# A fused two-layer sequence kernel: the attention's output projection in another bank, and its router and query steps one step apart

## What was changed

The output projection writes columns 384 to 512 of psS1 instead of psX, and is issued ahead of the scores of each tile's last block, which then wait for it; VectorE's addition of the inputs moves ahead in its step, and the next scores in that bank wait for it. The transpose of x1, its copy, the router, the gate and the counting move to later steps, the counting into the next tile, and the loop is 3 steps longer. The second query transpose and its copy move from steps 5 and 6 to 6 and 7; the next tile's query product moves from step 7 to the following step 0.

```diff
--- before.py
+++ after.py
@@ -109,7 +109,7 @@
     return sum(chunks_of(u) for u in range(t))
 
 
-N0, N1 = -2 * NB, NT * NB + 2 * NB
+N0, N1 = -2 * NB, NT * NB + 2 * NB + 3
 INDEX_END = NB * (NT - 2) - -1
 START_ROOM = 1.1
 TOP_STEPS = 12
@@ -372,6 +372,7 @@
         psI = [ctx.enter_context(nc.psum_tensor(f"psI{i}", [P, CH], F32)) for i in range(2)]
         psM = ctx.enter_context(nc.psum_tensor("psM", [P, CH], F32))
         PX = psX[:, 0:P]
+        PY = psS[1][:, 3 * P:4 * P]
 
         names = """ld_cst ld_tab ld_x ld_x2 ld_w ld_raw ld_late zeroed zslots kv_mm
             w_mm w_cp kproj kproj_cp rope_p lat_row key_l mu lrot kr_out val_out g_rot lT lT_cp rope rope_a
@@ -718,12 +719,17 @@
 
                 def scores(n):
                     t, b = divmod(n, NB)
-                    pe.wait_ge(s["k_ev"], n + 1)
-                    pe.wait_ge(s["q_cp"], 2 * t + 2)
                     if n >= 2:
                         pe.wait_ge(s["s_min"], n - 1)
                     if n >= 2 and (n - 2) // NB in ONE_HOT:
                         pe.wait_ge(s["vs_cp"], hot_order(n - 2) + 1)
+                    if b == 1 and t >= 2:
+                        pe.wait_ge(s["bn"], 3 * (t - 2) + 1)
+                    if b == NB - 1 and t >= 1:
+                        out_project(t - 1)
+                        pe.wait_ge(s["y_mm"], t)
+                    pe.wait_ge(s["k_ev"], n + 1)
+                    pe.wait_ge(s["q_cp"], 2 * t + 2)
                     if t in ONE_HOT:
                         values_transpose(n)
                     ps = psS[n % 2]
@@ -767,14 +773,16 @@
 
                 def out_project(t):
                     pe.wait_ge(s["o_cp"], NB * (t + 1))
+                    if t == NT - 1:
+                        pe.wait_ge(s["bn"], 3 * t)
+                    for h in range(NH):
+                        mm = pe.matmul(PY, OT[:, t % 2, :, :, h].rearrange("p b q -> p (b q)"), w_vo[:, h, :],
+                                       start=(h == 0), stop=(h == NH - 1), skip_group_check=True)
+                    mm.then_inc(s["y_mm"], 1)
+
+                def x1_transpose(t):
                     if t >= 1:
                         pe.wait_ge(s["rte"], t)
-                    for h in range(NH):
-                        mm = pe.matmul(PX, OT[:, t % 2, :, :, h].rearrange("p b q -> p (b q)"), w_vo[:, h, :],
-                                       start=(h == 0), stop=(h == NH - 1), skip_group_check=True)
-                    mm.then_inc(s["y_mm"], 1)
-
-                def x1_transpose(t):
                     pe.wait_ge(s["x1_n"], t + 1)
                     pe.transpose(PX, x1[:, t % 4, :], ident).then_inc(s["x1_t"], 1)
 
@@ -822,19 +830,21 @@
                     if 0 <= st + 1 < NT:
                         if b == 4:
                             q_transpose(st + 1, 0)
+                        if b == 6:
+                            q_transpose(st + 1, 1)
+                        if b == 0 and st + 1 >= 1:
+                            q_project(st + 1)
+                    if n == -NB - 1:
+                        q_project(0)
+                    if n == NB * (NT + 1):
+                        out_project(NT - 1)
+                    if 0 <= st - 2 < NT:
                         if b == 5:
-                            q_transpose(st + 1, 1)
-                    if 0 <= st + 2 < NT and b == 7:
-                        q_project(st + 2)
-                    if 0 <= st - 2 < NT:
-                        if b == 0:
-                            out_project(st - 2)
-                        if b == 3:
                             x1_transpose(st - 2)
-                        if b == 5:
+                        if b == 7:
                             router(st - 2)
-                        if b == 7:
-                            cumulate(st - 2)
+                    if 0 <= st - 3 < NT and b == 1:
+                        cumulate(st - 3)
                 second_tensor(pe)
 
             @block.scalar
@@ -1035,15 +1045,15 @@
                             q_copies(st + 1)
                         if b == 5:
                             q_evac(st + 1, 0)
-                        if b == 6:
+                        if b == 7:
                             q_evac(st + 1, 1)
                     if 0 <= st - 2 < NT:
                         if b == 2:
                             norm_scale(st - 2)
-                        if b == 4:
+                        if b == 6:
                             x1_copy(st - 2)
-                        if b == 6:
-                            gate_exp(st - 2)
+                    if 0 <= st - 3 < NT and b == 1:
+                        gate_exp(st - 3)
                 second_scalar(act)
 
             @block.vector
@@ -1261,9 +1271,11 @@
                         dve.wait_ge(s["p_nrm"], n - 1)
                     dve.reciprocal(rinv[:, n % 2:n % 2 + 1], psumr[:, n % 4:n % 4 + 1]).then_inc(s["orec"], 1)
 
-                def add_and_stats(t):
+                def add_inputs(t):
                     dve.wait_ge(s["y_mm"], t + 1)
-                    dve.tensor_tensor(xa[:, :], PX, xr[:, t, :], ALU.add).then_inc(s["bn"], 1)
+                    dve.tensor_tensor(xa[:, :], PY, xr[:, t, :], ALU.add).then_inc(s["bn"], 1)
+
+                def row_stats(t):
                     dve.wait_ge(s["bn"], 3 * t + 1)
                     dve.bn_stats(out=stats[:, 0, :], in_=xa[:, :]).then_inc(s["bn"], 1)
                     dve.wait_ge(s["bn"], 3 * t + 2)
@@ -1325,6 +1337,8 @@
                         g_rotate(n + 1)
                     if 0 <= n - LAG_M < NT * NB:
                         s_minimum(n - LAG_M)
+                    if b == 1 and 0 <= st - 2 < NT:
+                        add_inputs(st - 2)
                     if 0 <= n - LAG_R < NT * NB:
                         row_inverse(n - LAG_R)
                     if n == 1:
@@ -1339,8 +1353,10 @@
                         if b == 3:
                             q_rotate(st + 1, 1)
                     if 0 <= st - 2 < NT:
-                        if b == 6:
-                            route(st - 2)
+                        if b == 3:
+                            normalize(st - 2)
+                    if 0 <= st - 3 < NT and b == 0:
+                        route(st - 3)
                     for kind, t, i in index_steps.get(n, ()):
                         if kind == "sum":
                             combine(t, i)
@@ -1348,13 +1364,10 @@
                                 index_mask(t)
                         else:
                             topk_step(t, i)
-                    if 0 <= st - 2 < NT:
-                        if b == 1:
-                            add_and_stats(st - 2)
-                        if b == 2:
-                            normalize(st - 2)
-                        if b == 7:
-                            place(st - 2)
+                    if 0 <= st - 2 < NT and b == 1:
+                        row_stats(st - 2)
+                    if 0 <= st - 3 < NT and b == 2:
+                        place(st - 3)
                 second_vector(dve)
```

More of the change, by code:

```diff
@@ L769, in out_project @@
                     pe.wait_ge(s["o_cp"], NB * (t + 1))
-                    if t >= 1:
-                        pe.wait_ge(s["rte"], t)
+                    if t == NT - 1:
+                        pe.wait_ge(s["bn"], 3 * t)
                     for h in range(NH):
-                        mm = pe.matmul(PX, OT[:, t % 2, :, :, h].rearrange("p b q -> p (b q)"), w_vo[:, h, :],
+                        mm = pe.matmul(PY, OT[:, t % 2, :, :, h].rearrange("p b q -> p (b q)"), w_vo[:, h, :],
                                        start=(h == 0), stop=(h == NH - 1), skip_group_check=True)
@@ L777, in x1_transpose @@
                 def x1_transpose(t):
+                    if t >= 1:
+                        pe.wait_ge(s["rte"], t)
                     pe.wait_ge(s["x1_n"], t + 1)
```

## What the kernel has to compute

```python
# sparse attention over 2048 rows: 96 selected keys a query
key_c = (c_kv @ W_uk)[bi, idx]; value = (c_kv @ W_uv)[bi, idx]
scores = (einsum('bhld,bhlkd->bhlk', q_c, k_c) + einsum('bhld,blkd->bhlk', q_r, key_r)) * scale
out = einsum('bhlk,bhlkd->bhld', softmax(scores), v)
x1 = layernorm(x + out.reshape(B, L, N_HEAD * D_HEAD) @ W_out)
# router of the first expert block
logits = x1 @ w_router; top1 = argmax(softmax(logits))
pos = cumsum(onehot(top1), axis=0)[arange(T), top1] - 1
slot = where(pos < C, top1 * C + pos, E * C)
```

## Baseline

| | |
|---|---|
| median of 3 runs | 979.83 us |
| profiled execution | 988.1 us, span 986.3 us |
| TensorE busy (PE) | 893.7 us, 91% |
| VectorE busy (DVE) | 681.3 us, 69% |
| ScalarE busy (ACT) | 482.0 us, 49% |
| GpSimd busy (POOL) | 484.7 us, 49% |
| mean granted TensorE clock | 0.803 |
| chain that ended last | PE 71%, ACT 10%, DVE 9%, issue 5% |

### Its profile

The page is one execution under the profiler, slowest core; times in us unless marked ns, Lnnn a source line. Parts: engine busy times, 40 slices in busy tenths (PEclk is TensorE's granted clock), DMA queues, the critical chain, the costliest instruction groups (busy, mean ns, idle before and its releaser), DMA issues.

```text
span 986.3 us, 17003 instructions
## 1 busy us (share of the span) xinstructions
PE 893.7 (91%) x5505; PEld 548.5 (56%) x5505; DVE 681.3 (69%) x2043; ACT 482.0 (49%) x1337; POOL 484.7 (49%) x508
## 2 busy tenths in 40 slices
PE   6868999999999998999999999999999888879784
PEld 3334565656566565665665666676668433535352
DVE  2879788796798896968797898722122466686863
ACT  5446545473556757566566665544412143243230
POOL 4664747676603777777776727772000622202110
PEclk8775899888979879587796875755698998899897
DMA  8111222112200111111111101164026200000000
GB/s 251 40 33 21 49 51 43 38 32 47 36 4 14 30 28 30 28 31 31 27 31 27 27 14 27 32 147 114 5 74 161 53 0 0 1 1 11 11 12 11
DMA packets 57718, 39.92 MB, mean 40 GB/s; under 512 B 25408, under 2 KB 48672, under 8 KB 57504
## 3 DMA queue, kind: packets, MB, share of 16 engines
q1 hardware_dynamic: 40608, 21.82, 8.6%
q0 software_dynamic: 14336, 15.72, 8.4%
q10 hardware_dynamic: 2688, 1.31, 0.5%
HBM read 33.31 MB, written 5.54 MB: 39 GB/s over the span
## 4 chain that ended last, share of the span: by engine, by line
PE 71%; ACT 10%; DVE 9%; issue 5%; DMA 2%; POOL 1%; SPq 0%; ACTq 0%; POOLq 0%; DVEq 0%
PE psI L613 7%; PE psX L773 6%; PE psK L701 6%; PE psK L689 6%; PE psP L756 5%; PE psP L745 5%; PE psS L732 4%; PE psS L735 4%; PE psP L763 4%; PE psS L1656 3%; ACT R L850 3%; PE psM L675 2%; DVE G L1831 2%; ACT Q L931 2%; POOL R L1462 1%
## 5 line engine op out<-in xcount | busy, mean ns | idle before, releaser
L579 POOL DMA_INDIRECT G<-key_rows,idx x368 | 361.8, 983 | 209.3 <-issue 105.5
L978 ACT ACTIVATE PT<-psP 128x256 f32<-128x256 f32 x128 | 48.9, 382 | 199.2 <-PE psP L763 196.6
L613 PE MATMUL psI<-kiT,qiT 64*128 64x512 f32 (+5 forms) x320 | 106.9, 683 | 19.4 <-ACT R L850 19.4
L689 PE MATMUL psK<-cst,G 128*96 128x128 f32 x368 | 82.1, 364 | 4.8 <-ACT KT L954 3.3
L1061 DVE SCALAR_TENSOR_TENSOR SC<-R,w_i,SC 128x512 f32<-128x512 f32 (+5 forms) x120 | 78.5, 654 | 5.7 <-ACT R L850 2.9
L1091 DVE MAX8 top<-SC 128x8 f32<-128x128 f32 (+15 forms) x64 | 78.5, 1226 | 2.3
L1093 DVE FIND_INDEX8 idxf<-top,SC 128x8 uint32<-128x128 f32 (+15 forms) x64 | 78.2, 1222 | 0.0
L1254 DVE CUSTOM_DVE_ANT_0 S<-psS,cst 128x208 f32<-128x208 f32 x128 | 47.2, 368 | 44.6 <-PE psS L735 44.5
L850 ACT ACTIVATE R<-psI 128x512 f32<-128x512 f32 (+5 forms) x160 | 71.2, 493 | 8.8 <-PE psI L613 8.8
L946 ACT ACTIVATE PR<-PR,rinv 128x208 f32<-128x208 f32 x128 | 58.0, 453 | 31.1 <-DVE rinv L1262 31.1
L735 PE MATMUL psS<-klocT,Q 64*128 64x80 f32 x256 | 72.0, 371 | 0.0
(11 more groups left out here) (334 smaller groups left out, 1759.2 us busy)
## 6 DMA issues: line engine op xcount, KB each, us to landing
G<-key_rows,idx POOLq DMA_INDIRECT x368, 2.5
rtmp<-idx_rows SPq DMA_DIRECT2D x24, 128.0 KB, 3.3
xslots<-zrow SPq DMA_DIRECT2D x4, 320.0 KB, 9.3
SC<-xslots SPq DMA_DIRECT2D x8, 160.0 KB, 4.8
yslots<-SC ACTq DMA_DIRECT2D x8, 160.0 KB, 2.1
V<-val_rows SPq DMA_DIRECT2D x15, 80.0 KB, 2.2
xr<-in_x SPq DMA_DIRECT2D x1, 1024.0 KB, 9.4
qiT<-in_w_gate SPq DMA_DIRECT2D x4, 256.0 KB, 4.8
```

The lines of the kernel that those rows point to most:

```text
L579: pool.indirect_dma_start(ring[o % RING][:, g % GPB, DR:], None, key_rows, bass.IndirectOffsetOnAxis(ap=idx[:, t, g:g + 1], axis=0),).then ...
L613: pe.matmul(psI[i][:, 0:w], lhs, kiT[64 * i:64 * i + 64, CH * c:CH * c + w], start=True, stop=True).then_inc(s["i_mm"], 1)
L689: mm = pe.transpose(psK[0:KW, P * j:P * (j + 1)], ring[ring_order(n) % RING][:, j, :], ident)
```

## Expected

The prediction took TensorE, 91% busy, to set the pace. From 979.8 us it took off 10 for waits and added 3 for self-waits and 1.6 for the end: 974.4, forecast as 974.5 us, range 964 to 984.

## Timing with the edit

New time over old: 1.0115, so slower.

The kernel after takes 994.33 us (median of 10 runs, 992.65 to 996.82) where the kernel before takes 983.76 us (10 runs, 977.87 to 986.53). The ratio is 1.0115, 95% interval 1.0091 to 1.014: slower by 1.15%, 10.6 us. The forecast was 974.5 us. Medians and ranges count every run, while a ratio leaves out the slow runs, those over 1.5% above the fastest of the same kernel, and is estimated from the single runs, so that it can lie up to 0.5% from the quotient of the two medians.

The account below looks back on a forecast made before the run.

Parts of the forecast that it names:

- the wait for ScalarE's copy of the first query transpose: Second query transpose in psM waits on TensorE's path: 8.8 us, nearly all to come back, up to 12; 10 us taken off.
- that moved products cost nothing: In the tile steps no product is removed, only products and hand-offs moved; no term for changed product durations in the sum.
- the router's and the counting's extra distance: Inside the tiles TensorE did not wait for router or counting, so moving them further out gives nothing there.
- the clock: Main uncertainty: 1.00 during a projection, 0.50 behind; may shift either way, at worst half clock about 1 us longer per tile.
- the end: Last tile's transpose, router and counting sit two steps further out in all: six more unread wide products, 1.3 to 1.9 us.
- TensorE's wait for its own projection: After each projection TensorE waits for its own last product, 15 times: at most 6 us, estimated 3 us.

## Afterwards

### Why the prediction was wrong

The prediction was 974.5 us, faster. The kernel became slower: 994.33 us against 983.76, ratio 1.0115 (1.0091 to 1.014).

**The main cause.** The change puts two pieces of TensorE's work close behind the output projection: the counting's products in step 1 and the query product at the end of step 0. In the traces of before and after TensorE's granted clock falls from 1.00 to 0.50 within 3 us of the end of 13 and of 15 of the 16 projections, and at the others it is at 0.50 already. What stands there runs at the half clock, and the half clock lasts longer. With the counting alone moved there, the kernel before went from 983.81 to 1002.45 us (ratio 1.0178), while the moved products themselves took only 4.8 us more. With the change complete but for the counting, which goes two steps further, it took 983.49 us, ratio 0.9966; four of its ten runs were as long as after, at 993.65 to 1000.34 us. The five kernels that count in the step behind the projection took 988 to 1002 us, the six that don't 971 to 990 us. The time at the half clock, by clock and span as the median over all runs, was 366 to 381 us before, 424 us after, 427 us with the counting alone and 382 us with the counting two steps later.

**The second cause** is the query product. With the change's query steps alone the kernel took 971.22 us (ratio 0.9856) with the product ahead of the projection, and 989.45 us (ratio 1.0063) with it behind. Its pass took 680 ns in one and 1016 ns in the other. In the whole change, putting it ahead brought 994.33 us down to 988.28 and the ratio from 1.0115 to 1.0013. The two causes don't simply add: with the counting two steps later the product still stood behind the projection, at 1047 ns a pass and 30.3 us in all, and the loss was gone.

**Right: the wait for ScalarE's copy of the first query transpose.** The prediction took 8.8 to 12 us for it. The wait is gone from TensorE's waits, and in the profile after TensorE is idle for 8.0 us less than before. With the query steps alone and the product ahead of the projection the kernel gained 11.2 us (982.40 to 971.22), of which 4.1 came with the product alone, where the wait was still there, and 7.1 with the second transpose and its copy.

**Wrong, and the step that failed: that moved products cost nothing.** The prediction said that the change "removes no product from the tile steps; it moves products and hand-offs", that the router's and the counting's extra distance "gives nothing there", priced the waits, and left the products at the durations that they had had. A product moved from step 7, at the full clock, to behind the projection, at the half clock, doesn't keep its duration: the query product went from 19.7 to 30.8 us, the two counting products from 14.0 to 18.0 us. That alone is 15.1 us in the profiled executions, more than the 10 us that the waits were to bring, and the work around the moved products became longer too.

**Wrong in size: the clock.** The prediction saw that the clock was 1.00 during a projection and 0.50 behind it, and allowed for a shift "either way", of about 1 us a tile on the losing side. In the profiled executions the time at the half clock grew by 38 us. Some 25 of them lie between the starts of the first and the fifteenth projection, 1.8 us for each of the 14 tiles, and most of the rest in the end. The index products, which the change doesn't touch, went from 106.9 to 115.6 us with it.

**Wrong in size: the end.** The prediction expected 1.3 to 1.9 us for six more unread products in two more steps; the loop is three steps longer, with nine, and they took 3.8 us more (12.5 to 16.3). The way from the end of the next to last projection to the last slots took 25.0 us before and 31.5 us after. One step of scores and the counting's products of another tile came into it, and more of it ran at the half clock.

**Nearly free: TensorE's wait for its own projection.** Priced at 3 us, up to 6. In the chain the projection takes 4.13 us and 0.04 us of issue follows, which over 15 projections is 0.6 us. The projection's move as a whole still costs: alone it took 989.76 us against 983.70 (ratio 1.0058). That the last block's scores now run behind the projection fits this, but it was not tried apart from the bank and the wait.

**What stays open.** The parts don't add up: the router's moves alone took 1002.19 us (ratio 1.0215), and with the projection's move added it was 998.15 us (1.0119). Which property of a product makes the half clock last (its width, its depth, its share of weight loads) was not tried, nor whether another form of the projection would keep the clock up. Why work at the half clock keeps it there for longer is not shown either, only that moving it does. The kernel with the counting two steps later scatters from 974 to 1000 us with clocks of 0.823 to 0.789, so the length of the half clock also varies from run to run of one program.

### What to carry to other kernels

Before moving a product on TensorE, read the granted clock of the stretch that it leaves and of the one that it enters, and price it by passes of the same shape in that stretch; a gain of a few waits is soon spent. Here that price was not the whole: the counting's was 4.8 of the 18.6 us that its move cost, the query product's 10.3 of 18.2. In this kernel it paid to find the piece of work behind which the clock falls in every round, to put the wide product ahead of it, and to keep small hand-offs out of the step right behind it. When two calls of one step touch different banks, their order is a choice that can be worth 2%, and an experiment should say which comes first.

### What the runs showed of the hardware that was not expected

The clock falls to its half level while TensorE is busy without a gap, in this kernel mostly behind a projection of 16 passes with 32 rows of weights. In the trace of before the fall behind the projection at 624.67 us is in this stretch, with PE busy for all of it:

```profile
627.00:630.00 3.00, 3.00 (x16) 2.37 (x16) 2.79 (x9) 0.01 (x1) 2.25 (x3) 0.71 0.15 29
```

In the trace of after the clock stays at 0.50 for the 21 us from 366 to 387 us with PE busy for 21.00 of them.

The projection itself takes the same time at either clock. In the trace of before, one started at 624.67 us, with a mean clock of 0.93 over it, and one at 663.30 us with the clock at 0.50 throughout, as the chain and the stretch show:

```profile
624.67 4.15 PE psX L773 x16
...
663.30 4.11 PE psX L773 x16
```

```profile
663.00:666.00 3.00, 3.00 (x13) 2.86 (x13) 0.46 (x3) 0.51 (x3) 2.33 (x3) 0.50 1.20 285
```

Its weight loads took 331 ns each (median), longer than those of the router's product with all 128 rows (192 ns), and PEld was busy for 2.86 of these 3.00 us. So the projection seems paced by its loads, and it costs nothing extra to run it at the half clock, while the query product's pass goes from 0.70 to 1.02 us. The Trainium skill, "TensorE: Matmul & The Clock Gate", section "Step-by-step: what each phase is for", says that a load's time goes by its columns and not by its rows. The trace agrees that fewer rows make no shorter load; that 128 columns took 331 ns in one case and 192 ns in the other has another reason. The projection reads its weights at every eighth element; that this is the reason was not tried.
